# Mixture-of-experts stage: the read-out of a tile's second layer moved behind the next tile's last split on VectorE

## Chip, cores and metric

The kernel runs on one core of one Trainium2 chip. The metric is the device time in microseconds (us) of one launch. Before the change three runs took 863.17, 859.82 and 862.37 us, median 862.37 us.

## What is computed

Input x is 32 sequences of 128 tokens with 256 features. The reference adds two gated blocks to it:

```python
x = x + tanh(g_xattn) * attention(layernorm(x), ctx, ctx)     # 16 heads, causal
x = x + tanh(g_ffn)   * moe(layernorm(x))

def moe(x):                                   # D = 256, H = 1024, E = 8 experts
    logits = x @ Wr + br
    thresh = second largest logit of the token
    weights = softmax(where(logits >= thresh, logits, -inf))
    h = gelu(x @ W1[e] + b1[e])               # for each expert e
    return sum over e of weights[:, e] * (h @ W2[e] + b2[e])
```

4096 tokens each go to two experts.

## The kernel before

The first half of the kernel does attention and routing: it computes for each token its two experts, and scatters a row for each of them to a table in DRAM, sorted by expert and padded to tiles of 128 rows. At about 459 us TensorE starts the second half, the function `experts`, which the change touches. It runs over 71 tiles (`MAIN_TILES`), one expert each. A tile of 128 rows goes through these steps:

- TensorE, first layer (L1416): 48 matmuls of 128 columns, since weights and rows are each held as two fp16 parts. The 1024 hidden features lie in two halves of four chunks of 128; `h_psum` is raised after each half.
- ScalarE (L1290): eight GELUs of 128 x 128 with scale and bias, PSUM to `hf` in fp32; `gelu_ready` is raised after four (half 0) and after eight (half 1).
- VectorE, the split: for each half, L1333 makes the high fp16 part and L1334 the low part, into `hh`; L1334 raises `split_ready`.
- TensorE, second layer (L1430): 24 matmuls of 256 columns, 12 per half, each half after its `split_ready`; then `y_psum`.
- VectorE, L1314 (function `finish`): reads the result from PSUM, scales it, adds the expert's bias, writes `yb`; raises `yb_ready`.
- ScalarE, L1299: multiplies by the token's weight, `yb` to `yg`; raises `yg_ready`.
- Pool (GpSimd), L1265: an indirect DMA that adds the 128 rows of `yg` to the output in DRAM. It waits until the previous such scatter has landed (`added`); the name "scatter" means this one.

`hf`, `hh`, `yb`, `yg` and the PSUM banks exist twice, for even and odd tiles. ScalarE's L1299 of tile i therefore also waits for the scatter of tile i-2.

The order on each engine is written out by hand as a software pipeline: each engine's function `it(i, m, there)` is called for i from -8 to 70. In call i TensorE does the first layer of tile i+1 and then the second layer of tile i. ScalarE does the eight GELUs of tile i+1 and then L1299 of tile i. VectorE does the split of half 0 of tile i+1, then `finish` of tile i, then the split of half 1 of tile i+1. An engine executes its instructions in this order, so an instruction that waits for a semaphore holds up all behind it. Each use of a tile's expert number (`expert_of`, L1229) is a load from memory to a register on the engine that needs it, followed by a few register operations. The SP queue loads rows ahead by 8 tiles and, in its first iterations, the weights of the experts 4 to 7.

Of the kernel before, what the change touches and what calls it, by code (L numbers as in the profile page):

```python
# [9 lines left out]
ALU = mybir.AluOpType  # L10
# [4 lines left out]
B, S, D = 32, 128, 256  # L15
# [97 lines left out]
def there(g):  # L113

    return 0 <= g < NG if isinstance(g, int) else True
# [964 lines left out]
def rows_of_tiles(dve, step, env, lo, hi):  # L1080


    n = hi - lo
    small, tile_no = env["small"], env["tile_no"][:, 0:n]
    past, te, ts = env["past"][:, 0:n, :], env["te"][:, 0:n], env["ts"][:, 0:n]
    tile_expert, tile_row = env["tile_expert"][:, lo:hi], env["tile_row"][:, lo:hi]

    def by_tile(a):
        return a.unsqueeze(1).to_broadcast([1, n, E])

    step(dve.tensor_tensor(past, tile_no.unsqueeze(2).to_broadcast([1, n, E]), by_tile(small[0:1, 5, :]), ALU.is_ge))
    step(dve.tensor_reduce(te, past, AX, ALU.add))
    step(dve.tensor_tensor(past, past, by_tile(small[0:1, 3, :]), ALU.mult))
    step.later(dve.tensor_scalar(tile_expert, te, float(E - 1), None, ALU.min))
    step(dve.tensor_reduce(ts, past, AX, ALU.add))

    step(dve.tensor_tensor(ts, tile_no, ts, ALU.subtract))
    step.later(dve.tensor_scalar(te, te, float(REG), None, ALU.mult))
    step(dve.tensor_scalar(ts, ts, float(TILE), None, ALU.mult))
    step(dve.tensor_tensor(ts, ts, te, ALU.add))  # L1100
    step(dve.tensor_scalar(tile_row, ts, float(E * REG), None, ALU.min))
# [54 lines left out]
def experts(nc, env):  # L1156
# [8 lines left out]
    with ExitStack() as stack:  # L1165
        def sb(name, shape, dt=F32):
            return stack.enter_context(nc.sbuf_tensor(name, shape, dt))

        def sem(name):
            return stack.enter_context(nc.semaphore(name))  # L1170

        b2_all = sb("b2_all", [P, E, D])
# [5 lines left out]
        yb = [sb(f"yb{i}", [P, D]) for i in range(2)]  # L1178
        yg = [sb(f"yg{i}", [P, D]) for i in range(2)]
        HB = bank[1:5]  # L1180
        YB = [bank[5], bank[6]]

        b2_in = sem("b2_in")
# [3 lines left out]
        y_psum, yb_ready, yg_ready = sem("y_psum"), sem("yb_ready"), sem("yg_ready")  # L1187
# [3 lines left out]
        def settled(eng):  # L1191

            eng.sem_inc(waits_taken, 1)  # L1193

        def pipeline(eng, it, lo, hi):

            def peeled(a, b):
                for i in range(a, b):
                    it(i, i % RING, lambda k, i=i: lo <= i + k < hi)

            first = -(-(lo + 1) // RING) * RING if hi > MAIN_TILES else hi
            rounds = (hi - AHEAD - first) // RING if hi > MAIN_TILES else 0
            peeled(lo - AHEAD, first)
            if rounds:
                with eng.Fori(0, rounds) as u:
                    for m in range(RING):
                        it(u * RING + (first + m), m, lambda k: True)
            peeled(first + RING * rounds, hi)
# [10 lines left out]
        def when(eng, ok, s, value):  # L1219

            if ok:
                eng.wait_ge(s, value)

        def before(i, n):

            return i >= n if isinstance(i, int) else True

        def expert_of(eng, i):
            return eng.value_load(tile_expert[0:1, bass.ds(i, 1)], min_val=0, max_val=E - 1)  # L1229
# [5 lines left out]
        with nc.Block() as block:  # L1235

            @block.sync
            def _(sp):
                def it(i, m, there):
                    if there(AHEAD) and not (isinstance(i, int) and i + AHEAD == 0):  # L1240

                        j, k = i + AHEAD, (m + AHEAD) % RING
                        when(sp, before(j, RING), added, added_value(j - RING))
                        settled(sp)
                        load_rows(sp, env, tile_row[0:1, bass.ds(j, 1)], xh[k], gates[k], k)
                    if isinstance(i, int) and 0 <= i < E - EARLY:

                        sp.wait_ge(weights_in, 16 * 2 * (EARLY + i))
                        load_weights(sp, wts, w_dram, EARLY + i, weights_in)

                sp.dma_start(b2_all[:, :, :].rearrange("p e d -> p (e d)"), b2.partition_broadcast(P)).then_inc(b2_in, 16)
                all_tiles(sp, it)
                sp.wait_ge(weights_in, 16 * 2 * E)
                sp.wait_ge(b2_in, 16)
# [49 lines left out]
            @block.vector  # L1304
            def _(dve):
                step = Links(dve, dve_steps)

                def finish(i, m):
                    e = expert_of(dve, i)
                    if isinstance(i, int) and i == 0:  # L1310
                        dve.wait_ge(b2_in, 16)
                    dve.wait_ge(y_psum, i + 1)
                    when(dve, before(i, 2), yg_ready, i - 1)
                    dve.scalar_tensor_tensor(out=yb[m % 2][:, :], in0=YB[m % 2][:, 0:D],  # L1314
                                             scalar=yscale[:, bass.ds(e, 1)],
                                             in1=b2_all[:, bass.ds(e, 1), :].rearrange("p a d -> p (a d)"),
                                             op0=ALU.mult, op1=ALU.add).then_inc(yb_ready, 1)

                def it(i, m, there):
                    if there(1):  # L1320

                        e = expert_of(dve, i + 1)
                        b = (m + 1) % 2
                        for half in range(2):
                            if half == 1 and there(0):
                                finish(i, m)
                            c = slice(4 * half, 4 * half + 4)
                            dve.wait_ge(gelu_ready, (i + 1) * 2 + half + 1)

                            when(dve, half == 0 and before(i + 1, 2), y_psum, i)  # L1330
                            high = hh[b][:, 0, c, :].rearrange("p c t -> p (c t)")
                            full = hf[b][:, c, :].rearrange("p c t -> p (c t)")
                            step(dve.tensor_scalar(high, full, hscale[:, bass.ds(e, 1)], None, ALU.mult))  # L1333
                            dve.scalar_tensor_tensor(out=hh[b][:, 1, c, :].rearrange("p c t -> p (c t)"), in0=full,  # L1334
                                                     scalar=hscale[:, bass.ds(e, 1)], in1=high,
                                                     op0=ALU.mult, op1=ALU.subtract).then_inc(split_ready, 1)
                    if there(0) and not there(1):
                        finish(i, m)
                    settled(dve)
                    step.restart()  # L1340

                settled(dve)
                step.restart()
                pipeline(dve, it, 0, MAIN_TILES)
                ties = dve.value_load(mostint[0:1, 0:1], min_val=0, max_val=E)
                with dve.If(ties > 2):
                    for lo in range(MAIN_TILES, ALL_TILES, MAIN_TILES):
                        step(dve.tensor_scalar(tile_no[:, :], tile_no[:, :], float(MAIN_TILES), None, ALU.add))
                        rows_of_tiles(dve, step, table, lo, min(lo + MAIN_TILES, ALL_TILES))
                    dve.sem_inc(rest_ready, 1)  # L1350
                    step.restart()
                    pipeline(dve, it, MAIN_TILES, ALL_TILES)

            @block.tensor
            def _(pe):
                expert, numbers = {}, {}

                def expert_in_turn(i):


                    if i not in numbers:
                        at = slice(i, min(i // GROUP * GROUP + GROUP, MAIN_TILES))
                        _, values = nc.values_load_multi_w_load_instructions(
                            tile_expert[0:1, at], engines=(mybir.EngineType.PE,), min_val=0, max_val=E - 1,
                            skip_runtime_bounds_check_because=(
                                "the table's experts are clamped to E - 1" if i >= RING else None))
                        numbers.update(zip(range(at.start, at.stop), values))
                    return numbers[i]
# [116 lines left out]
```

## Time and profile before

| what | value |
|---|---|
| median of three runs | 862.37 us |
| profiled execution | 863.17 us |
| its span, first to last instruction | 861.4 us |
| TensorE busy | 773.6 us (90%) |
| VectorE busy | 576.9 us (67%) |
| ScalarE busy | 486.8 us (57%) |
| Pool busy | 351.4 us (41%) |

One execution is recorded, so single numbers belong to it and not to the median. Busy time leaves out register loads, semaphore waits and DMA issues. PE is TensorE, DVE is VectorE, ACT is ScalarE, POOL is GpSimd; a q behind the name (DVEq) is the engine's sequencer. "Idle before" is the time for which an engine had nothing to do before an instruction, with the instruction that released it behind the arrow; "issue" means that the profile shows nothing it waited for.

### The profile page before, as it was taken

How to read it: one execution, taken by the hardware profiler on the slowest of the kernel's cores; microseconds unless marked ns; L12 is line 12 of the kernel's file. 1: busy time of each engine (PE TensorE's matmuls, PEld its weight loads, DVE VectorE, ACT ScalarE, POOL GpSimd, SP SyncE). 2: the span in 40 equal slices, each digit the busy share in tenths (PEclk: the TensorE clock that was granted, in tenths of full speed). 3: DMA queues.
4: the chain of work that ended last, by engine and by line, in shares of the span. 5: the costliest groups of instructions: out<-in, count | busy, mean ns of one | idle time of the engine just before them, and what ended most of it. 6: DMA issues, size and time to landing. Idle time of an engine off the chain costs nothing. (4 is left out here: it accounts for less than half of the span.)

```text
span 861.4 us, 27595 instructions
## 1 busy us (share of the span) xinstructions
PE 773.6 (90%) x8684; PEld 718.2 (83%) x8685; DVE 576.9 (67%) x1457; ACT 486.8 (57%) x1205; POOL 351.4 (41%) x390
## 2 busy tenths in 40 slices
PE   4489999999999999999726998999999999999993
PEld 3389888888889888889716987999999999999992
DVE  2358999999999999999872535555555555555552
ACT  2145666556656665566513636666666666666662
POOL 2233655556666555566540213223332332332232
PEclk9699999999999999999957998999999999999997
DMA  8867877777888888898245895543333433332221
GB/s 189 148 107 160 180 131 147 158 165 145 183 186 173 177 208 206 212 211 194 89 164 95 240 244 78 78 54 53 53 53 53 58 53 54 53 54 32 27 27 22
DMA packets 124028, 105.84 MB, mean 123 GB/s; under 512 B 60928, under 2 KB 117632, under 8 KB 121728
## 3 DMA queue, kind: packets, MB, share of 16 engines
q1 hardware_dynamic: 110032, 85.51, 46.6%
q0 software_dynamic: 13296, 18.23, 13.6%
q8 instruction: 65, 1.06, 0.6%
q14 instruction: 59, 0.48, 0.2%
q10 hardware_dynamic: 576, 0.56, 0.2%
HBM read 36.54 MB, written 32.19 MB: 80 GB/s over the span
## 5 line engine op out<-in xcount | busy, mean ns | idle before, releaser
L1265 POOL DMA_INDIRECT out_rows<-yg,gates x71 | 113.5, 1599 | 291.9 <-ACT yg L1299 218.1
L1290 ACT ACTIVATE hf<-bank,b1t,gscale 128x128 f32<-128x128 f32 x568 | 206.7, 467 | 31.7 <-PE bank L1416 29.5
L1416 PE MATMUL bank<-xh,wts 128*128 128x128 f16 x3408 | 204.7, 221 | 15.1 <-issue 15.1
L1416 PEld LDWEIGHTS bank<-xh,wts 128*128 x3408 | 199.1, 99 | 16.9 <-issue 15.2
L1430 PE MATMUL bank<-wts,hh 128*128 x1704 | 200.8, 275 | 5.7 <-DVE hh L1334 5.0
L1430 PEld LDWEIGHTS bank<-wts,hh 128*128 128x128 f16 x1704 | 164.5, 99 | 26.1 <-issue 6.8
L540 POOL TENSOR_SCALAR_AFFINE_SELECT xh<-rowmax 128x512 bf16<-128x512 bf16 x128 | 94.2, 736 | 138.1 <-DVE rowmax L792 121.3
L1044 PE MATMUL bank<-va,probs 128*128 128x102 f32 x1024 | 138.9, 277 | 10.0 <-DVE ao L740 9.9
L1333 DVE TENSOR_SCALAR hh<-hf,hscale 128x512 f16<-128x512 f32 x142 | 69.0, 486 | 117.7 <-ACT hf L1290 116.4
L1044 PEld LDWEIGHTS bank<-va,probs 128*128 128x128 f32 x1024 | 125.6, 192 | 13.5 <-DVE ao L740 8.0
L1334 DVE SCALAR_TENSOR_TENSOR hh<-hf,hscale,hh 128x512 f16<-128x512 f32 x142 | 106.8, 752 | 5.0
L1299 ACT ACTIVATE yg<-yb,gates 128x256 f32<-128x256 f32 x71 | 36.1, 508 | 125.4 <-DVE yb L1314 107.5
L621 ACT ACTIVATE probs<-bank 128x512 f32<-128x512 f32 x128 | 76.3, 596 | 42.9 <-PE bank L997 42.7
L792 DVE TENSOR_REDUCE rowmax<-bank 128x4 bf16<-128x512 f32 x128 | 87.6, 685 | 19.1 <-PE bank L950 12.5
L1314 DVE SCALAR_TENSOR_TENSOR yb<-bank,yscale,b_all 128x256 f32<-128x256 f32 x71 | 34.3, 483 | 70.1 <-PE bank L1430 69.9
L552 POOL DMA_INDIRECT token_rows<-pay,slots x64 | 66.4, 1037 | 18.2 <-issue 11.3
L997 PE MATMUL bank<-wts 96*128 96x128 bf16 x512 | 73.5, 220 | 0.0
L995 PE MATMUL bank<-negident,xh 128*128 128x128 bf16 x512 | 73.2, 220 | 0.3 <-POOL xh L540 0.3
L950 PE MATMUL bank<-wts 128*128 128x128 bf16 x512 | 50.0, 221 | 20.2 <-DMA wts<-queries 16.8
L950 PEld LDWEIGHTS bank<-wts 128*128 128x128 bf16 x512 | 39.2, 100 | 26.2 <-issue 23.3
L997 PEld LDWEIGHTS bank<-wts 96*128 96x128 bf16 x512 | 50.3, 98 | 1.8
L995 PEld LDWEIGHTS bank<-negident,xh 128*128 128x128 bf16 x512 | 50.0, 98 | 0.9 <-POOL xh L540 0.4
(169 smaller groups left out, 988.4 us busy)
## 6 DMA issues: line engine op xcount, KB each, us to landing
wts<-in_W SPq DMA_DIRECT2D x16, 1024.0 KB, 6.8
wts<-keys SPq DMA_DIRECT2D x96, 128.0 KB
wts<-queries SPq DMA_DIRECT2D x96, 128.0 KB
split_weights<-wts SPq DMA_DIRECT2D x8, 1024.0 KB, 5.1
wts<-split_weights SPq DMA_DIRECT2D x8, 1024.0 KB
xin<-in_x SPq DMA_DIRECT2D x16, 256.0 KB, 2.7
cin<-in_ctx_in SPq DMA_DIRECT2D x16, 256.0 KB, 3.1
out_rows<-x SPq DMA_DIRECT2D x16, 256.0 KB
```

What stands on the lines that cost most here:

```text
L540: pool.affine_select(out=cover[n % 4][:, :, :], in_=rowmax[n % 2][:, :].unsqueeze(2).to_broadcast([P, 4, P]), compare_op=ALU.is_ge, fill=M ...
L621: act.activation(probs[q % 4][:, :, :].rearrange("p a q -> p (a q)"), TB[q % 2][:, :], ACT.Exp, scale=float(DK) ** -0.5).then_inc(exp_read ...
L792: dve.tensor_reduce(rowmax[n % 2][:, :], SB[n % 2][:, :].rearrange("p (a k) -> p a k", a=4), AX, ALU.max).then_inc(max_ready, 1)
L950: last = pe.matmul(ps[:, a * P:(a + 1) * P], qfull[par][:, h, tok], kfull[par][:, h, tok], start=True, stop=True)
L995: pe.matmul(ps[:, a * P:(a + 1) * P], cover[m % 4][:, a, :], negident[:, :], start=True, stop=False)
L997: last = pe.matmul(ps[:, a * P:(a + 1) * P], kst[i][:, h, tok], qst[i][:, h, tok], start=False, stop=True)
L1044: last = pe.matmul(OB[:, h * VA:(h + WIDE) * VA], probs[m % 4][:, a, :], va[i][:, b, h, :].unsqueeze(1).to_broadcast([P, WIDE, VA]), start ...
L1265: pool.indirect_dma_start(out=out[:, :], out_offset=bass.IndirectOffsetOnAxis(ap=numbers, axis=0), in_=yg[m % 2][:, :], in_offset=None, co ...
L1290: last = act.activation(hf[b][:, c, :], HB[2 * b + half][:, c % 4 * TILE:(c % 4 + 1) * TILE], ACT.Gelu, bias=b1t[:, bass.ds(e, 1), c], sca ...
L1334: dve.scalar_tensor_tensor(out=hh[b][:, 1, c, :].rearrange("p c t -> p (c t)"), in0=full, scalar=hscale[:, bass.ds(e, 1)], in1=high, op0=A ...
L1416: last = pe.matmul(HB[2 * b + half][:, c % 4 * TILE:(c % 4 + 1) * TILE], weight(expert[1], first_at(wp, k, c), P), xh[(m + 1) % RING][:, x ...
L1430: last = pe.matmul(YB[b][:, 0:D], hh[b][:, hp, c, :], weight(expert[0], second_at(wp, c), D), start=q == 0, stop=q == 23)
```

## The change

`finish` is dissolved. Its body, unchanged, moves to the end of VectorE's part of a call, behind the splits of both halves. VectorE's order in call i is now: split of half 0 of tile i+1, split of half 1 of tile i+1, L1314 of tile i. No instruction and no semaphore is added or taken away. The last call, in which no tile i+1 exists, is the same in both.

```diff
-                def finish(i, m):
-                    e = expert_of(dve, i)
-                    if isinstance(i, int) and i == 0:
-                        dve.wait_ge(b2_in, 16)
-                    dve.wait_ge(y_psum, i + 1)
-                    when(dve, before(i, 2), yg_ready, i - 1)
-                    dve.scalar_tensor_tensor(out=yb[m % 2][:, :], in0=YB[m % 2][:, 0:D],
-                                             scalar=yscale[:, bass.ds(e, 1)],
-                                             in1=b2_all[:, bass.ds(e, 1), :].rearrange("p a d -> p (a d)"),
-                                             op0=ALU.mult, op1=ALU.add).then_inc(yb_ready, 1)
-
                 def it(i, m, there):
                     if there(1):
 
                         e = expert_of(dve, i + 1)
                         b = (m + 1) % 2
                         for half in range(2):
-                            if half == 1 and there(0):
-                                finish(i, m)
                             c = slice(4 * half, 4 * half + 4)
                             dve.wait_ge(gelu_ready, (i + 1) * 2 + half + 1)
...
-                    if there(0) and not there(1):
-                        finish(i, m)
+                    if there(0):
+
+                        e = expert_of(dve, i)
+                        if isinstance(i, int) and i == 0:
+                            dve.wait_ge(b2_in, 16)
+                        dve.wait_ge(y_psum, i + 1)
+                        when(dve, before(i, 2), yg_ready, i - 1)
+                        dve.scalar_tensor_tensor(out=yb[m % 2][:, :], in0=YB[m % 2][:, 0:D],
+                                                 scalar=yscale[:, bass.ds(e, 1)],
+                                                 in1=b2_all[:, bass.ds(e, 1), :].rearrange("p a d -> p (a d)"),
+                                                 op0=ALU.mult, op1=ALU.add).then_inc(yb_ready, 1)
                     settled(dve)
                     step.restart()
```

## Rows read from the trace of the kernel before

**Rows 1.** Busy time by stretch: stretch, length, engines' busy us, clock, DMA share, GB/s.
```profile
560.00:840.00 280.00, 280.00 (x3804) 265.60 (x3802) 151.63 (x265) 180.53 (x477) 85.00 (x53) 1.00 0.34 48
60.00:420.00 360.00, 343.11 (x3258) 317.94 (x3257) 327.09 (x939) 218.79 (x511) 206.77 (x258) 1.00 0.79 171
520.00:526.00 6.00, 5.48 (x28) 4.04 (x29) 3.26 (x7) 3.78 (x11) 1.54 (x1) 0.50 0.65 106
```

**Rows 2.** Chain of waits, one pair of 58: start, us, what.
```profile
833.89 2.68 PE bank L1416 x48
836.57 2.62 PE bank L1430 x24
```

**Rows 3.** Timeline, a steady tile: start, us, engine, line, operation [idle before].
```profile
839.99 0.51 ACT L1299 ACTIVATE yg<-yb,gates 128x256 f32<-128x256 f32 x1 [1.65 <-DMA out_rows<-yg,gates]
...
840.73 2.91 ACT L1290 ACTIVATE hf<-bank,b1t,gscale 128x128 f32<-128x128 f32 x8 [0.24 <-PE bank L1416]
...
844.67 0.48 DVE L1314 SCALAR_TENSOR_TENSOR yb<-bank,yscale,b_all 128x256 f32<-128x256 f32 x1 [1.03 <-PE bank L1430]
845.07 0.48 DVE L1333 TENSOR_SCALAR hh<-hf,hscale 128x512 f16<-128x512 f32 x1
845.29 0.51 ACT L1299 ACTIVATE yg<-yb,gates 128x256 f32<-128x256 f32 x1 [1.65 <-DVE yb L1314]
```

**Rows 4.** The end of the kernel: two rows of the timeline, one of the chain.
```profile
846.47 1.48 PE L1430 MATMUL bank<-wts,hh 128*128 x12 [0.66 <-DVE hh L1334]
...
852.91 1.54 POOL L1265 DMA_INDIRECT out_rows<-yg,gates  x1 [4.75 <-DMA out_rows<-yg,gates]
...
846.61 5.52 DMA out_rows<-yg,gates
```

**Rows 5.** Timeline of ScalarE and VectorE, the first tiles of the stage.
```profile
462.06 1.50 ACT L1290 ACTIVATE hf<-bank,b1t,gscale 128x128 f32<-128x128 f32 x4 [12.73 <-PE bank L1416]
464.57 4.53 ACT L1290 ACTIVATE hf<-bank,b1t,gscale 128x128 f32<-128x128 f32 x12 [1.00 <-PE bank L1416]
...
466.11 0.49 DVE L1333 TENSOR_SCALAR hh<-hf,hscale 128x512 f16<-128x512 f32 x1 [1.14 <-ACT hf L1290]
...
470.25 0.48 DVE L1314 SCALAR_TENSOR_TENSOR yb<-bank,yscale,b_all 128x256 f32<-128x256 f32 x1 [1.13 <-PE bank L1430]
```

**Rows 6.** Timeline of VectorE and TensorE where L1314 found its input ready.
```profile
510.09 0.75 DVE L1334 SCALAR_TENSOR_TENSOR hh<-hf,hscale,hh 128x512 f16<-128x512 f32 x1
510.95 0.48 DVE L1314 SCALAR_TENSOR_TENSOR yb<-bank,yscale,b_all 128x256 f32<-128x256 f32 x1
...
519.10 0.49 DVE L1333 TENSOR_SCALAR hh<-hf,hscale 128x512 f16<-128x512 f32 x1 [6.49 <-ACT hf L1290]
519.62 0.75 DVE L1334 SCALAR_TENSOR_TENSOR hh<-hf,hscale,hh 128x512 f16<-128x512 f32 x1
520.50 0.48 DVE L1314 SCALAR_TENSOR_TENSOR yb<-bank,yscale,b_all 128x256 f32<-128x256 f32 x1
...
520.52 5.28 PE L1430 MATMUL bank<-wts,hh 128*128 x24 [3.67 <-DVE hh L1334]
```

**Rows 7.** Lines L1229 and L1314: durations min/median/max in ns; waits in us, times.
```profile
L1229 DVEq TENSOR_LOAD <-tile_expert x142: 299/304/550, 457.4 to 845.8; - x142
...
  PE bank L1430: 69.9, 69
```

**Rows 8.** Chain of waits, a slow scatter: start, us to landing.
```profile
507.74 8.81 DMA out_rows<-yg,gates
```

**Rows 9.** Timeline of ScalarE around the slow scatters: tiles 7, 6, 8 and 9.
```profile
498.50 2.93 ACT L1290 ACTIVATE hf<-bank,b1t,gscale 128x128 f32<-128x128 f32 x8 [0.24 <-PE bank L1416]
507.14 0.51 ACT L1299 ACTIVATE yg<-yb,gates 128x256 f32<-128x256 f32 x1 [5.71 <-DMA out_rows<-yg,gates]
507.89 2.95 ACT L1290 ACTIVATE hf<-bank,b1t,gscale 128x128 f32<-128x128 f32 x8 [0.24 <-issue]
...
517.46 2.90 ACT L1290 ACTIVATE hf<-bank,b1t,gscale 128x128 f32<-128x128 f32 x8 [0.24 <-issue]
```

## The prediction

> **What bounds the kernel now.** I read the busy times by stretch, then the chain of waits, then the timeline of single tiles. The diff touches only the expert stage, 71 tiles from about 462 us to the end of the span. Between 560 and 840 us TensorE is busy for all 280 us at full clock, VectorE for 152, ScalarE for 181 and Pool for 85 [rows 1]. The chain there only alternates between two groups of matmuls: 2.68 us for the first layer of one tile and 2.62 us for the second layer of the tile before it, with no other engine in between, 5.30 us a tile [rows 2]. So work on other engines is free as long as they keep up with 5.30 us a tile. The question is whether the new order on VectorE still does.
>
> **How the engines are chained.** Call G the start of a tile's eight GELUs. One period of the timeline, for the last tile, 70, with G = 840.73 [rows 3]: the second layer of tile 69 ends at about 844.5; L1314 (`finish`, the read of PSUM that makes yb) starts at 844.67 = G + 3.94; the split of half 1 of tile 70 follows it on VectorE (L1333 at 845.07); ScalarE's gating copy L1299 (yg of tile 69) starts at 845.29. In ScalarE's own order yg of tile i comes before the GELUs of tile i+2: 839.99 to 840.73, 0.74 us. The period is TensorE's 5.30, for L1314 is released by TensorE in 69 of 71 tiles [rows 7].
>
> **The change, part by part.** It adds and removes nothing: the same register loads, two split pairs and one L1314 per tile, no DMA, no new semaphore. L1314 of tile i moves from in front of the split of half 1 of tile i+1 to behind it.
>
> What the split gains: it no longer waits for the second layer of tile i. In the steady stretch that is worth nothing, since TensorE wants half 1 only after a first layer and half a second one, and the chain shows no wait for it [rows 2]. At the very end no first layer is left, and TensorE waits 0.66 us for L1334 [rows 4]. That stall goes, and what is late next is the scatter: Pool's last issue, at 852.91, is released by the landing of the scatter before it and not by yg [rows 4]. Worth 0; without that cover it would be a gain of 0.66.
>
> What L1314 loses: it is now queued behind a wait for `gelu_ready` of half 1, so behind all eight GELUs of tile i+1. ScalarE's yg of tile i waits for L1314, and the GELUs of tile i+2 are queued behind yg. This closes a ring through ScalarE and VectorE alone: GELUs of i+1, split of half 1 of i+1, L1314 of i, yg of i, GELUs of i+2. Its length, each term read where the same neighbours run now without another wait:
> - G to L1333 of half 1: eight GELUs take 2.90 us [rows 3]. Four starting at 464.57 are tile 0's half 1; four take 1.50 (the row at 462.06), and L1333 starts at 466.11, so 0.04 behind the last [rows 5]. Together 2.94. (Half 0 has a register operation in front and takes 1.64 for four, 0.14 behind, 517.46 to 519.10 [rows 6, 9]; that would make it 3.04.)
> - L1333 to L1334: 0.52, and L1334 to L1314 with TensorE's work long done: 0.86 and 0.88, in the two places where it happens [rows 6]. That is more than L1334's 0.75, since VectorE's load of the expert's number (0.30) and register operations lie in between [rows 7]; they stay in front of L1314. I take 0.52 + 0.87.
> - L1314 to yg: 0.62 [rows 3].
> - yg to the next GELU: 0.74, or 0.75 (507.14 to 507.89) where the profile shows no wait for TensorE [rows 3, 9]. It is ScalarE's own overhead and not the wait for the first layer.
>
> Sum: 2.94 + 0.52 + 0.87 + 0.62 + 0.74 = 5.69 us, against TensorE's 5.30. The ring becomes the bound, by 0.39 us a tile; L1314 would start at G + 4.33 instead of G + 3.94.
>
> Low bound of the ring: L1314 as close behind L1334 as L1333 is now behind L1314 (0.40 for one that takes 0.48, 0.08 less than its duration [rows 3]; so 0.67 for 0.75): 5.49. High bound: 3.04 + 0.52 + 0.88 + 0.62 + 0.75 = 5.81. I take 5.69, as each term is read between the very instructions concerned, and keep both ends for the range.
>
> **Where the ring bites.** First tiles: the first L1314 starts at 470.25 [rows 5]. In the new order it comes behind the twelve GELUs from 464.57 (4.53 us): 469.10 + 0.04 + 0.52 + 0.87 = 470.53, 0.28 later; then GELUs of tile 2 at 470.53 + 0.62 + 0.74 = 471.89, and of tile 7 at 471.89 + 5 x 5.69 = 500.34 instead of 498.50 [rows 9]. This lag of 1.84 us is absorbed: up to about 517 us scatters are slow, the one issued at 507.74 takes 8.81 us to land [rows 8], and yg waits for the scatter two tiles back and not for L1314. Yg of tile 6 starts at 507.14 so, after 5.71 us of waiting [rows 9], while the ring would allow it at 500.34 + 4.95 = 505.29 (4.95 is G + 4.33 + 0.62). So the GELUs of tile 9 stay at 517.46. If the scatters shift with their yg instead, up to 1.84 us stay; that goes into the range.
>
> From tile 9 on no scatter is late enough to cover the ring. Tile 70's GELUs start at 517.46 + 61 x 5.69 = 864.55 instead of 840.73: 23.8 us later. TensorE runs ahead until its slack over the split is used up, and then follows with gaps of 0.39 us a tile in front of its second layer; the slack is no help at the end, since L1314 and the scatters follow the ring. Tail: yg of tile 69 at G + 4.95 instead of G + 4.56 (845.29 - 840.73), 0.39 more, and the scatters of 69 and 70 follow as now. Tile 69's took 5.52 us from issue to landing [rows 4]; how long it takes in another execution moves both kernels alike.
>
> **Sum.** 23.8 + 0.4 = 24.2 us on the profiled execution's 863.17 us (span 861.4 and 1.8 around it): 887.4. The median of the runs shown, 862.37, is 0.8 below it; I say 887.0, 2.9% slower. Own bounds: 61 x (5.49 - 5.69) = -12, 61 x (5.81 - 5.69) = +7, and +1.8 from the start.
>
> **TensorE's clock.** In the new order TensorE would idle 0.39 of 5.69 us, 7%, in small gaps. In 360 us of the attention stage it idles 16.9 us, 4.7%, also scattered, at clock 1.00; only behind an idle time of 3.67 us did 24 matmuls of the second layer take 5.28 us, at clock 0.50 [rows 1, 6]. So I count no loss. The Trainium skill, "TensorE: Matmul & The Clock Gate", section "A second HAM failure mode: psum-queue depth-cycling", says that short idle times between groups of matmuls, if frequent, make the clock swing between its two levels. By this trace's attention stage it stays at the full one (2.4 GHz); by that rule the time would be rival B's.
>
> **Rivals.**
>
> A, the ring stays hidden (not slower). It decides at 5.30: with terms that overlap by 0.39 us more than read, TensorE stays the bound at 5.30 a tile, and only L1314's 0.39 us in front of the last scatters shows: 862.4 + 0.4 = 862.8. For it: ScalarE is busy for 64% and VectorE for 54% of the stretch [rows 1], which looks like room. Against it: busy shares don't count register loads and hand-overs, and even the low bound, 5.49, is over 5.30. Chance 5%.
>
> B, the clock falls in the new gaps. A second layer at half clock costs 5.28 - 2.62 = 2.66 us [rows 2, 6] with no slack left. Once in ten tiles, 6 x 2.66 = 16: 903 us; in every tile, 61 x (5.28 + 2.68 - 5.69) = 138: 1025 us. Against it the attention stage's clock. Chance 7%.
>
> C, the ring binds but near its low bound, or more of the lag is hidden by slow scatters than I count: 61 x (5.49 - 5.30) = 11.6, and 0.4: 874 to 880. Chance 8%.
>
> **How the numbers follow.** Forecast 80%, with 880 to 896 as its own range; A 5%, B 7%, C 8%. The range 877 to 896 holds the forecast and part of C. A measurement of this kernel tells about 0.5%, 4.3 us, from no change. Forecast, B and C are slower: 0.95. A is within: 0.04, and 0.01 is left for faster, for which I find no mechanism over 0.7 us.
>
> **What would show it.** GELU batches 5.69 us apart instead of 5.30 from about tile 10 on. L1314 behind L1334 by 0.87, with hardly a wait for TensorE where it now waits 69.9 us in 69 tiles [rows 7]. L1333 waiting for L1290 before both halves. TensorE waiting up to 24 us for L1334, in gaps under 0.5 us, with granted clock 1.00 between 560 and 840 us. A chain of waits through L1290, L1333, L1334, L1314 and L1299. The lag at tile 9 near zero. It would be wrong if the period stayed 5.30 with TensorE busy throughout (A), or if the granted clock fell in that stretch (B); another period would show which hand-over was mis-sized.

## The result: 3.3% slower

| | before | after |
|---|---|---|
| median | 862.77 us (4 runs) | 891.93 us (4 runs) |
| ratio | 1 | 1.0334, 95% interval 1.0292 to 1.0376 |
| forecast | | 887.0 us, range 877 to 896 |

A second series of the changed kernel gave 886.97 us against 860.49 us, ratio 1.0324 (1.0285 to 1.0362), on another occasion and with its own runs of the kernel before. The ratios in this document are those on record, taken over the timed rounds; they are not the quotients of the two medians, which would be 1.0338 and 1.0308. The first profiled execution of the changed kernel (895.73 us, span 893.9 us) was a disturbed one, 2.8 us above the slowest of the others. So the rows below are of the second series' profile (span 885.0 us), unless they say otherwise; the first has the same pattern. The new line numbers: L1320 and L1321 are the split (L1333 and L1334 before), L1331 is `finish` (L1314), L1412 and L1426 are the two layers (L1416 and L1430). ScalarE's and Pool's lines are as before.

One period of the timeline, VectorE, ScalarE and TensorE (start, us, engine, line, operation, idle before it):

```profile
698.53 0.51 ACT L1299 ACTIVATE yg<-yb,gates 128x256 f32<-128x256 f32 x1 [2.02 <-DVE yb L1331]
...
699.28 2.90 ACT L1290 ACTIVATE hf<-bank,b1t,gscale 128x128 f32<-128x128 f32 x8 [0.24 <-issue]
...
700.91 0.48 DVE L1320 TENSOR_SCALAR hh<-hf,hscale 128x512 f16<-128x512 f32 x1 [2.52 <-ACT hf L1290]
701.44 0.75 DVE L1321 SCALAR_TENSOR_TENSOR hh<-hf,hscale,hh 128x512 f16<-128x512 f32 x1
702.21 0.49 DVE L1320 TENSOR_SCALAR hh<-hf,hscale 128x512 f16<-128x512 f32 x1
...
702.33 2.78 PE L1426 MATMUL bank<-wts,hh 128*128 x24 [0.21 <-DVE hh L1321]
702.73 0.75 DVE L1321 SCALAR_TENSOR_TENSOR hh<-hf,hscale,hh 128x512 f16<-128x512 f32 x1
703.60 0.48 DVE L1331 SCALAR_TENSOR_TENSOR yb<-bank,yscale,b_all 128x256 f32<-128x256 f32 x1
704.21 0.51 ACT L1299 ACTIVATE yg<-yb,gates 128x256 f32<-128x256 f32 x1 [2.04 <-DVE yb L1331]
...
704.96 2.90 ACT L1290 ACTIVATE hf<-bank,b1t,gscale 128x128 f32<-128x128 f32 x8 [0.23 <-issue]
```

From GELUs to GELUs 704.96 - 699.28 = 5.68 us, where it was 5.30. The two readings that matter are the releasers. L1331 starts 0.12 us behind the end of L1321 (703.48 to 703.60) and waits for no other engine; its old form waited for TensorE [rows 3]. The GELUs wait for "issue", nothing outside ScalarE, where they named TensorE's first layer [rows 3]; the first layer (L1412, 48 matmuls) of that tile had ended 2.84 us before them, at 696.44.

The chain of waits over half of this period (start, us, what; a q behind an engine is its sequencer). Where it read only 2.68 and 2.62 us of TensorE [rows 2], TensorE no longer occurs:

```profile
702.21 0.50 DVE hh L1320
702.73 0.33 DVE hh L1321
703.09 0.19 DVEq L1229
...
703.46 0.09 DVEq L1331
...
703.60 0.50 DVE yb L1331
...
704.21 0.29 ACT yg L1299
704.53 0.15 ACTq L1229
704.83 0.07 ACTq L1290
```

The waits of L1331 over the whole kernel (us in total, times), which were 69.9 us in 69 tiles for TensorE [rows 7]:

```profile
  PE bank L1426: 2.9, 1
  issue: 2.6, 6
```

And busy time and clock between 560 and 840 us, to be read against the first of [rows 1]. TensorE has fallen from 280.00 to 268.17 us, VectorE and ScalarE have less to do per microsecond than before, though they set the pace; the clock is 1.00:

```profile
560.00:840.00 280.00, 268.17 (x3525) 245.28 (x3524) 144.47 (x245) 167.24 (x441) 79.23 (x49) 1.00 0.36 46
```

### The profile page after: what moved, and what is told of

It is laid out like the page before. It is cut to its first block and busy times, and to the rows that moved or that the text cites. A ratio compares the mean times of both kernels' runs of the same rounds, so it can differ in the third digit from the quotient of the medians.

```text
span 893.9 us, 27595 instructions
## 1 busy us (share of the span) xinstructions
PE 786.2 (88%) x8684; PEld 720.4 (81%) x8685; DVE 582.6 (65%) x1457; ACT 486.0 (54%) x1205; POOL 352.4 (39%) x390
## 5 line engine op out<-in xcount | busy, mean ns | idle before, releaser
L1426 PE MATMUL bank<-wts,hh 128*128 x1704 | 203.9, 276 | 24.8 <-DVE hh L1321 21.5
L1412 PE MATMUL bank<-xh,wts 128*128 128x128 f16 x3408 | 204.4, 220 | 15.2 <-issue 15.2
L1412 PEld LDWEIGHTS bank<-xh,wts 128*128 x3408 | 198.8, 99 | 16.8 <-issue 15.2
L1426 PEld LDWEIGHTS bank<-wts,hh 128*128 128x128 f16 x1704 | 162.7, 99 | 57.3 <-issue 37.2
L1320 DVE TENSOR_SCALAR hh<-hf,hscale 128x512 f16<-128x512 f32 x142 | 69.1, 486 | 201.6 <-ACT hf L1290 199.9
L1299 ACT ACTIVATE yg<-yb,gates 128x256 f32<-128x256 f32 x71 | 36.1, 508 | 157.3 <-DVE yb L1331 140.7
L1321 DVE SCALAR_TENSOR_TENSOR hh<-hf,hscale,hh 128x512 f16<-128x512 f32 x142 | 106.7, 751 | 5.1
L950 PE MATMUL bank<-wts 128*128 128x128 bf16 x512 | 50.5, 222 | 24.1 <-DMA wts<-queries 20.7
L950 PEld LDWEIGHTS bank<-wts 128*128 128x128 bf16 x512 | 39.6, 101 | 30.1 <-issue 27.0
L804 DVE SCALAR_TENSOR_TENSOR wts<-wts,wnow 128x512 f16<-128x512 f32 (+1 forms) x64 | 47.9, 750 | 0.0
```

Of the source, the lines that this page charges most:

```text
L950: last = pe.matmul(ps[:, a * P:(a + 1) * P], qfull[par][:, h, tok], kfull[par][:, h, tok], start=True, stop=True)
L1412: last = pe.matmul(HB[2 * b + half][:, c % 4 * TILE:(c % 4 + 1) * TILE], weight(expert[1], first_at(wp, k, c), P), xh[(m + 1) % RING][:, x ...
L1426: last = pe.matmul(YB[b][:, 0:D], hh[b][:, hp, c, :], weight(expert[0], second_at(wp, c), D), start=q == 0, stop=q == 23)
```

## Experiments

The theory was the ring: GELUs of tile i+1, split of half 1, `finish` of i, yg of i, GELUs of i+2. Every experiment has three timed rounds against the kernel before; "period" is the median distance of L1299 from tile 10 on, read from the timeline. Ratios are to the kernel before in the same series.

| label | what differs from the changed kernel | period, us | time, us | ratio (95%) |
|---|---|---|---|---|
| e0_after_again | nothing | 5.68 | 886.97 | 1.0324 (1.0285 to 1.0362) |
| e1_yg_later | L1299 one tile later on ScalarE | 5.30 | 866.06 | 1.0060 (1.0033 to 1.0086) |
| e2_mid_pair | `finish` inside the pair of half 1 | 5.67 | 890.39 | 1.0333 (1.0286 to 1.0380) |
| e3_load_early | VectorE's load for `finish` early | 5.48 | 877.17 | 1.0191 (1.0158 to 1.0225) |
| e9_mid_pair_load_early | both of the last two | 5.30 | 860.01 | 0.9999 (0.9963 to 1.0035) |
| e4_after_extra | a fill in the ring | 5.68 | 890.58 | 1.0377 (1.0311 to 1.0444) |
| e10_load_early_extra | load early, and the fill | 5.64 | 886.69 | 1.0319 (1.0255 to 1.0383) |
| e5_before_extra | kernel before, with the fill | 5.30 | 860.40 | 0.9999 (0.9967 to 1.0032) |
| e11_both_loads_early | VectorE's and ScalarE's loads early | 5.30 | 858.42 | 1.0007 (0.9979 to 1.0034) |
| e6_before_yg8 | kernel before, eight yg buffers | 5.30 | 855.32 | 0.9935 (0.9909 to 0.9961) |
| e7_after_yg8 | eight yg buffers | 5.67 | 881.29 | 1.0234 (1.0182 to 1.0286) |
| e8_cut_yg8 | L1299 later, eight yg buffers | 5.30 | 855.77 | 0.9943 (0.9912 to 0.9975) |

### The changed kernel again

> The changed kernel once more, for an undisturbed profile. Theory: GELU batches 5.68 us apart, time about 891 us, 28 to 30 us over the kernel before; of that about 23.5 us (61 periods of 0.38) between tiles 9 and 70, and the rest before tile 9, since one scatter more falls into the stretch of slow landings. Rival for the excess over the 24 us forecast: the part before the expert stage is slower, in which case the first GELU starts about 2 us later than in the kernel before here too.

Measured: 1.0324, period 5.68, 26.5 us over the kernel before where 28 to 30 was expected. Its first GELU starts at 459.23 us, 2.8 us earlier than in the trace before, so the loss does not come from the part in front of the expert stage (over all traces of this document the first GELU starts between 458.9 and 468.0 us, though no edit touches anything before it). What it holds between tiles 9 and 70 is read below.

### Cutting the ring on ScalarE

```diff
 for half in range(2):
+    if half == 1 and there(-1):
+        gated(i - 1, (m - 1) % RING)      # L1299 of tile i-1
     act.wait_ge(h_psum, (i + 1) * 2 + half + 1)
...
-if there(0):
...
+if there(0) and not there(1):
+    if there(-1):
+        gated(i - 1, (m - 1) % RING)
+    gated(i, m)
```

> From the changed kernel; on ScalarE L1299 of tile i-1 now stands between the two GELU halves of tile i+1, VectorE's order stays as changed. Theory (ring through ScalarE and VectorE): the ring is cut, the remaining one (four GELUs, split, L1314, yg) is about 4.3 us, TensorE's 5.30 us period returns and the time is 862 to 864 us. Rival (VectorE itself, or TensorE's wait for the split, is what costs): still about 890 us.

Measured: period 5.30, and TensorE busy 200.00 of 200 us between 600 and 800 us. VectorE's new order is untouched in this kernel, so the order by itself costs nothing in the steady stretch; it costs through ScalarE's wait. But 0.6% is left (0.3 to 0.9%), a little more than I expected. The eight buffers below bear on that.

### Which part of the ring is VectorE's work

```diff
 step(dve.tensor_scalar(high, full, ...))                 # L1333
+if half == 1 and there(0):
+    finish(i, m)
 dve.scalar_tensor_tensor(out=hh..., in1=high, ...)       # L1334
```

> L1314 of tile i is put between L1333 and L1334 of half 1 of tile i+1, with its own load of the expert number in front. Theory: what counts behind L1333 is not L1334's 0.75 us but the register load and its operations, some 0.8 us, which start here when L1333 has ended; so the ring is as long as in the changed kernel, 5.6 to 5.7 us a period, 885 to 892 us. Rival (the ring holds L1334's duration): it shrinks by 0.75 to 4.9 us, TensorE is the bound again, 863 us.

Taking L1334's 0.75 us out of the ring changes nothing: 5.67. The timeline of VectorE shows why:

```profile
701.33 0.49 DVE L1331 TENSOR_SCALAR hh<-hf,hscale 128x512 f16<-128x512 f32 x1
...
702.69 0.48 DVE L1314 SCALAR_TENSOR_TENSOR yb<-bank,yscale,b_all 128x256 f32<-128x256 f32 x1 [0.88 <-DVE hh L1331]
703.09 0.74 DVE L1334 SCALAR_TENSOR_TENSOR hh<-hf,hscale,hh 128x512 f16<-128x512 f32 x1
```

In this kernel L1331 is the first of the pair and L1314 is `finish`. VectorE is idle for 0.88 us between them, and 1.36 us pass from start to start, nearly the 703.60 - 702.21 = 1.39 of the changed kernel with L1334's work in between. The register load for the expert's number and the operations on it fill that time; the vector work ran in their shadow.

```diff
 e = expert_of(dve, i + 1)
+if there(0):
+    done = expert_of(dve, i)
 b = (m + 1) % 2
```

> The changed kernel with VectorE's load of the expert number for L1314 moved to the start of the call, in front of both splits. Theory: L1334 to L1314 goes from 0.86 to about 0.75 or less, L1334's own duration, so the period is 5.55 to 5.58 us and the time 6 to 8 us under the changed kernel's. Rival (the load is hidden behind L1334 already): no change, 5.68 us.

Measured: period 5.48, 0.20 less where 0.10 to 0.13 was expected, and 9.8 us less time than the changed kernel where 6 to 8 was expected. The distance from the second of the pair to `finish`, which was 0.87, is now

```profile
700.24 0.75 DVE L1323 SCALAR_TENSOR_TENSOR hh<-hf,hscale,hh 128x512 f16<-128x512 f32 x1
700.91 0.48 DVE L1333 SCALAR_TENSOR_TENSOR yb<-bank,yscale,b_all 128x256 f32<-128x256 f32 x1
```

0.67 us. That is the figure from which the prediction had its low bound, 5.49, and with it the terms measured in the changed kernel add up to 2.93 + 0.52 + 0.67 + 0.61 + 0.75 = 5.48.

> L1314 between L1333 and L1334 of half 1, with its register load moved in front of both splits. Theory (the ring is G to L1333, L1333 to L1314, then yg and the next GELUs; loads out of it): L1333 to L1314 falls from 1.36 to about 0.5 to 0.6 us, the ring to some 4.9 us, under TensorE's 5.30; period 5.30, time within 1% of the kernel before, 861 to 867 us. Rival (something in the new order other than the ring costs time): a period over 5.4 and over 875 us.

Both edits together: period 5.30, no difference to the kernel before that can be measured. Each of the two had covered the other: L1334's work all of it beside the load (e2), the load all but 0.20 us beside L1334 (e3). Only with both out of the way does the ring fall under 5.30. Its new length is not read directly, since `finish` now waits for TensorE again; where this kernel catches up behind a long period it takes 4.95 to 4.96 us, so the ring is no longer than that.

### A known amount of work in and out of the ring

```diff
+extra = sb("extra", [P, D])
...
 dve.scalar_tensor_tensor(out=hh..., ...).then_inc(split_ready, 1)
+if half == 1:
+    dve.memset(extra[:, :], 0.0)
```

> The changed kernel with one needless VectorE instruction, a fill of 128x256 fp32, behind L1334 of half 1, so inside the ring; its result is not used. Theory: the register load runs beside it, so that L1314 comes later by the fill's duration less the 0.1 us in which VectorE idled before L1314: 0.1 to 0.35 us more a tile, period 5.8 to 6.0, 7 to 24 us over the changed kernel. Rival (VectorE at 54% has room for it): no change.

This missed. The period stays at 5.68, and the time's interval overlaps that of the changed kernel. I had allowed the load's shadow only 0.1 us.

```profile
703.97 0.75 DVE L1322 SCALAR_TENSOR_TENSOR hh<-hf,hscale,hh 128x512 f16<-128x512 f32 x1
704.73 0.27 DVE L1326 MEMSET extra<- 128x256 f32 x1
704.92 0.40 DVE L1334 SCALAR_TENSOR_TENSOR yb<-bank,yscale,b_all 128x256 f32<-128x256 f32 x1
705.45 0.51 ACT L1300 ACTIVATE yg<-yb,gates 128x256 f32<-128x256 f32 x1 [2.03 <-DVE yb L1334]
```

The fill follows the split with no gap and `finish` (here L1334) is recorded 0.95 us behind the split instead of 0.87, yet shorter, 0.40 instead of 0.48, so that it ends where it did. So the fill fits in the space that the load leaves, 0.12 us of idle time and a `finish` that is recorded shorter; what shortens that record no run here shows.

> The changed kernel with VectorE's register load early and the needless fill of 128x256 behind L1334 of half 1. In the kernel with the fill alone it cost nothing, since it ran beside the register load. Theory: with the load gone from that place L1334 to L1314 is VectorE's own time, so the fill's 0.19 to 0.27 us now counts: 0.67 becomes 0.86 to 0.94, period 5.67 to 5.75, 12 to 18 us over the kernel with the early load alone. Rival (VectorE has room there in any case): period 5.48.

With the load gone from there the same fill counts: 5.64 instead of 5.48, 9.5 us more than with the early load alone (886.69 against 877.17; the two are from different series, by the ratios 1.3%). Both are under the lower ends that I had given, 5.67 and 12 us. The timeline of VectorE shows how much of the fill counts:

```profile
703.74 0.75 DVE L1324 SCALAR_TENSOR_TENSOR hh<-hf,hscale,hh 128x512 f16<-128x512 f32 x1
704.49 0.27 DVE L1328 MEMSET extra<- 128x256 f32 x1
704.68 0.36 DVE L1336 SCALAR_TENSOR_TENSOR yb<-bank,yscale,b_all 128x256 f32<-128x256 f32 x1
```

`finish` (here L1336) starts 0.94 us behind the split instead of 0.67, as expected, but its record is 0.36 us long instead of 0.48. So its end comes 0.15 us later, and the period grows by 0.16 and not by the fill's 0.27.

> The same needless fill in the same place in the kernel before, where L1314 stands ahead of the split of half 1. Theory: no ring passes through that place, VectorE idles behind it until the next GELUs; period 5.30, no change (within 0.5%).

Outside the ring it costs nothing, 5.30 and 0.9999. The same fill of 0.27 us has three prices here: none outside the ring, none beside the load, 0.16 us a tile in the ring without the load.

### The ScalarE term of the ring

```diff
 e = expert_of(act, i)
+if isinstance(i, int) and i + 2 < MAIN_TILES:
+    ahead[i + 2] = expert_of(act, i + 2)     # used by the next GELUs
 act.wait_ge(yb_ready, i + 1)
```

> The changed order of work in full, with two register loads moved: VectorE's for L1314 ahead of the splits, ScalarE's for the next GELUs ahead of L1299's wait. Theory: yg to the next GELU falls from 0.74 to 0.45 to 0.55 us, the ring from 5.48 to 5.2 to 5.3, at or under TensorE's 5.30; period 5.30, time within 0.5% of the kernel before. Rival (0.74 is not the load but ScalarE's hand-over from L1299 to L1290): period stays 5.48, about 877 us.

With the whole order of the change kept and two register loads moved, the loss is gone. Right behind the slow scatters, where ScalarE is still catching up, the ring shows at its own length, in the timeline of ScalarE:

```profile
524.57 0.51 ACT L1303 ACTIVATE yg<-yb,gates 128x256 f32<-128x256 f32 x1 [1.84 <-DVE yb L1337]
524.98 2.88 ACT L1292 ACTIVATE hf<-bank,b1t,gscale 128x128 f32<-128x128 f32 x8
529.70 0.51 ACT L1303 ACTIVATE yg<-yb,gates 128x256 f32<-128x256 f32 x1 [1.84 <-DVE yb L1337]
```

yg to GELUs takes 0.41 instead of 0.74, and the period is 529.70 - 524.57 = 5.13. From about tile 17 on it is 5.30: TensorE is the bound again.

### The slow scatters of the first tiles

```diff
-yg = [sb(f"yg{i}", [P, D]) for i in range(2)]
+yg = [sb(f"yg{i}", [P, D]) for i in range(8)]
...
-when(act, before(i, 2), added, added_value(i - 2))
+when(act, before(i, 8), added, added_value(i - 8))
```

> The kernel before with eight yg buffers instead of two, so that ScalarE's L1299 waits for the scatter eight tiles back and not two. Theory (the slow scatters of the first tiles hold up the GELUs through yg, and with them TensorE): the stall near 500 to 520 us goes, GELU batches run 5.30 us apart from tile 2 on, 6 to 9 us less, 852 to 855 us; the scatters catch up later at under 5 us each. Rival (TensorE is held there by the weights or rows that are being loaded): no gain.

> The changed kernel with eight yg buffers, so that no slow scatter holds up ScalarE. Theory: the stall at the start and the ring add up and do not cover each other; without the stall the kernel takes some 5 to 8 us less than the changed one, period 5.68 from tile 1 on, so 70 x 0.38 = 27 us more than the kernel before with eight buffers: about 881 us. Rival (the forecast's step: the stall absorbs the ring's lag of the first tiles): the difference to its partner with eight buffers is larger than that of the two plain kernels, and it gains under 4 us on the changed kernel.

> The changed VectorE order with L1299 of the tile before last between ScalarE's GELU halves (ring cut) and eight yg buffers. Theory: period 5.30 from tile 1 on and no stall, 853 to 858 us, like the kernel before with eight buffers or within 2 us of it. Rival (the 0.6% that cutting the ring alone left over belongs to the new order itself): 860 us or more.

The kernel before gains 0.65% (0.39 to 0.91%), so ScalarE's wait for a scatter two tiles back was what held the stage up there, not weights or rows. In the timeline of ScalarE at the same place as [rows 9] the waits of over 5 us for a DMA are gone:

```profile
500.77 0.51 ACT L1299 ACTIVATE yg<-yb,gates 128x256 f32<-128x256 f32 x1 [1.65 <-DVE yb L1314]
501.52 2.90 ACT L1290 ACTIVATE hf<-bank,b1t,gscale 128x128 f32<-128x128 f32 x8 [0.24 <-PE bank L1416]
506.53 0.51 ACT L1299 ACTIVATE yg<-yb,gates 128x256 f32<-128x256 f32 x1 [2.11 <-DVE yb L1314]
```

From the first GELU to yg of tile 69 the kernel before takes 383.2 us and 375.3 with eight buffers, 7.9 less. The changed kernel takes 411.3 in the second profile and 415.1 in the first, and 404.0 with eight buffers, 7.3 or 11.1 less. By the medians the eight buffers save it 5.7 us (886.97 to 881.29, of two series), and the kernel before 6.0 (861.30 to 855.32). So the stall is worth about as much with the ring as without it, and ring and stall add up; a covering of 1 or 2 us would be lost in the spread of these figures. Eight buffers and the cut ring come out at 0.9943, like the kernel before with eight buffers; so what the cut ring alone had left, 0.6%, goes with the scatters' stall and is no cost of VectorE's order.

The kernel before with eight yg buffers, and the cut one with eight, both beat the kernel before and the changed one. The two can't be told apart.

## Why the prediction held, and where it missed

**The bound and the ring: right, and shown.** The period went from 5.30 to 5.68 where 5.69 was forecast, and each term can be read in the rows of the period above. G is 699.28:

| term | forecast | measured |
|---|---|---|
| G to L1333 of half 1 | 2.94 | 2.93 (702.21) |
| to L1334 | 0.52 | 0.52 |
| to L1314 | 0.87 | 0.87 |
| to yg | 0.62 | 0.61 |
| to the next GELUs | 0.74 | 0.75 |

Cutting it (e1), shortening it by moving loads (e3, e9, e11) and lengthening it (e10) each moved the period in the direction that the ring says; e3 and e10 did so by other amounts than expected, and e4, meant to lengthen it, did not. One thing the forecast did not see: a second path of the same length. The split of half 0 ends at 701.44 + 0.75 = 702.19 and the eight GELUs at 702.18, so VectorE itself and ScalarE release half 1 together; the chain of waits takes now the one, now the other.

**The 0.87 us: right as read.** I took it over L1334's 0.75 because the register load lies in it. e2 and e3 show that the load sets it and not the work: without the work it stayed (1.36 us from L1333 to L1314 instead of 1.39), and without the load it fell to 0.67.

**What the split gains: nothing, as argued.** In the steady stretch nothing is regained. At the end Pool's last scatter still waits for the one before to land, in the same view as [rows 4]:

```profile
876.24 1.54 POOL L1265 DMA_INDIRECT out_rows<-yg,gates  x1 [2.84 <-DMA out_rows<-yg,gates]
```

It is released by the scatter, not by yg (873.90). The 0.66 us stall of TensorE before the last half second layer does not pay. TensorE's last second layer waits 3.00 us for its first split and then stands in the timeline as one group of 24, but neither reaches the last scatter. The landing before it took 3.61 us instead of 5.52, which hides some of the loss: from tile 70's GELUs to the end 885.0 - 865.59 = 19.4 us, against 861.4 - 840.73 = 20.7 before, though L1314's 0.4 us is in it. The forecast had set this landing aside as something that "moves both kernels alike", and that step failed too: it took 5.2 to 5.5 us in all three traces with VectorE's old order (the kernel before, e5, e6) and 3.6 to 4.8 us in the ten with the new order in which the chain names it. So it goes with the order; why was not tested.

**"This lag of 1.84 us is absorbed": the step that failed.** From the first GELU to the GELUs of tile 9 it was 516.33 - 459.23 = 57.10 us, against 517.46 - 462.06 = 55.40 before, so 1.7 us stayed; in the first profile of the changed kernel 524.59 - 464.46 = 60.13, so 4.7. The prediction had named the other case ("if the scatters shift with their yg") and put up to 1.84 us for it into the range, but counted nothing. I had fixed the landing times of the slow scatters and asked whether the ring would arrive before them. But a scatter is issued behind its yg and the next waits for it. Pool's timeline shows the issues:

```profile
474.83 1.59 POOL L1265 DMA_INDIRECT out_rows<-yg,gates  x1 [4.02 <-ACT yg L1299]
483.19 1.55 POOL L1265 DMA_INDIRECT out_rows<-yg,gates  x1 [6.76 <-DMA out_rows<-yg,gates]
491.76 1.54 POOL L1265 DMA_INDIRECT out_rows<-yg,gates  x1 [7.03 <-ACT yg L1299]
500.76 1.53 POOL L1265 DMA_INDIRECT out_rows<-yg,gates  x1 [7.46 <-ACT yg L1299]
510.47 1.53 POOL L1265 DMA_INDIRECT out_rows<-yg,gates  x1 [8.18 <-ACT yg L1299]
515.82 1.54 POOL L1265 DMA_INDIRECT out_rows<-yg,gates  x1 [3.81 <-issue]
```

Four distances of 8.4 to 9.7 us, where the trace before had three of 9.4 to 9.6. The pairs with eight buffers show no fall of the stall's price when the ring is there. That the rest is the ring's lag is argued and not shown. The same stretch took 52.4 to 55.4 us in the four traces with a period of 5.30, two buffers and ScalarE's old order of work (the kernel before, e5, e9, e11), and 56.8 to 60.1 in the six with a ring over 5.30; but e3, whose ring is shorter by 0.20, has 59.0, and e1, where the ring is cut and yg comes later for another reason, has 58.1. So a later yg goes with a longer stretch of slow scatters, and the excess does not follow the ring's length. Why it was 1.7 us in one trace of the changed kernel and 4.7 in the other stays open.

**61 x 0.39 = 23.8 us: mis-sized, 26.0 measured.** Tile 9's GELUs to tile 70's took 865.59 - 516.33 = 349.26 us, against 840.73 - 517.46 = 323.27. The periods at 5.68 account for 61 x 5.68 = 346.5; the other 2.8 us are ten periods that are 0.2 to 0.4 us longer (tiles 11, 21, 26, 36, 45, 51, 59, 61, 64 and 66). In the trace of the kernel before only two of these ten are longer than 5.30, tiles 11 and 36, and the one at tile 36 is made up by the next (5.67, then 4.93): there they are covered by TensorE, and here they stand in the ring one by one. The forecast had no term for them.

Together: 1.7 + 26.0 - 1.3 (the end) = 26.4 us from the first GELU on, against 24.2 forecast, in the second series' profile. In the first profile it is 4.73 + 26.74 - 1.37 = 30.1 us. That the second series' median, 886.97, meets the forecast's 887.0 is luck: its own kernel before stands at 860.49, so the loss is 26.5 us there and 29.2 in the first series, not 24.6.

**TensorE's clock: right.** Between 560 and 840 us TensorE idles 11.8 of 280 us by the rows, and the clock is 1.00. In the period shown its gap reads 0.21 us (5.68 - 5.30 = 0.38 would be my estimate of the true one, since the ends of matmuls are modelled). Among the slow scatters the clock fell as it did before: 4.30 us without work end at 513.72, and between 512 and 518 us it reads 0.72. The Trainium skill, "TensorE: Matmul & The Clock Gate", section "A second HAM failure mode: psum-queue depth-cycling", tells of a kernel in which frequent short idle times between groups of matmuls make the clock swing between its two levels. With 39 such waits for L1321, 10.7 us in total, this trace shows no fall between 560 and 840 us, so the measurement decides for the full level here.

**The rivals.** A is refuted by the period, B by the clock. C did not come: the ring was not near its low bound, and less of the lag was hidden at the start than I had counted, not more.

## What to carry to other kernels

Before an instruction is moved behind another wait, follow whom it releases and what that one has queued behind it: if the path comes back to the same wait, it is a ring, and its length sets the pace however idle each engine looks. Sum the ring from start to start of neighbours that already run unhindered somewhere in the trace, register loads and hand-overs included, and compare with the bound; if it is over by little, moving a register load ahead of the wait can be worth more than removing vector work. Small irregularities that the old bound covered will show on the new one, and a stall elsewhere is no sure cover, since its end may move with what you delay.

## What the runs showed that I had not expected

- The ring kernels have longer periods at the same tiles. The ten tiles named above occur in both traces of the changed kernel, each 0.2 to 0.4 us over 5.68, and nine of them in e2 as well; e4, with one instruction more, shares five (11, 26, 45, 61, 64), and e3 and e10 four (11, 26, 45, 64). In the second profile at tile 11 it is 0.34 us of "issue" between the sequencer's operation for L1299 (538.24) and L1299 (538.57). That they are tied to the tile speaks against chance; the cause was not tested.
- A fill of 128x256 that follows the split adds nothing beside a register load, and 0.16 us (5.64 - 5.48) without it, less than its own 0.27 us, since the record of the instruction behind it is shorter by 0.12 us.
- ScalarE's hand-over from L1299 to the GELUs is 0.74 to 0.75 us with a register load between and 0.41 without, shorter than L1299's own 0.51 us.
